# x sent ahead of the probabilities, a first stage re-dealt around an early scale of wc, and two probability buffers in the last stage

## The chip, the cores and the metric

The kernel runs on one core of one Trainium2 chip. The metric is the device time of one execution in microseconds (us). PE is TensorE, DVE VectorE, ACT ScalarE, POOL GpSimd and SP SyncE; a "q" behind a name is that engine's sequencer, which also issues its DMAs.

## The reference

Eight graphs of 1,024 nodes with 256 features pass through two layers. `adj` is 1 where two nodes are joined. For each layer `k`:

```python
q = jnp.einsum('bnd,fd->bnf', x, Wq[k]) + bq[k]
kk = jnp.einsum('bnd,fd->bnf', x, Wk[k]) + bk[k]
scores = jnp.einsum('bof,bif->boi', q, kk) / SCALE
scores = jnp.where(mask, -10000000000.0, scores)
attn = jax.nn.softmax(scores, axis=2)
attn = jnp.where(mask, 0.0, attn)
ctx = jnp.einsum('boi,bid->bod', attn, x)
ctx = jnp.einsum('bnd,ed->bne', ctx, Wc[k])
x = layer_norm(x + ctx, ln_g[k], ln_b[k])
```

with B, N, E, FF = 8, 1024, 256, 128 and `mask = adj == 0`.

## The kernel before

**Stages and steps.** Graphs go in four pairs. A pair is four stages (two graphs times two layers, stage s: side s % 2, layer s // 2), a stage eight steps t of one tile of 128 rows each; g = 8 s + t counts the steps of a pair. The first stage (p = 0, g = 0 to 7) has a loop and a schedule of its own; after it the body of a pair runs from g = 8 to 39, so that it also begins the first stage of the next pair.

**Numbers in halves.** Every operand of a product is scaled and split into two fp16 parts, high (made by ACT) and low (made by DVE: value times scale minus high), and a product is three matmuls: high by high, high by low, low by high. The scales are powers of two from the largest values: `weight_scale` makes those of the weights, after a "reach" (the largest sum over rows, spread over the partitions by a transpose on PE, L1145), `x_scale` and `graph_scale` those of x, after a "peak". They are chains of tiny DVE instructions (L850, L853, L856 and L881, L884, L887), each of which waits for the one before.

**One step.** PE makes the scores of tile g (L1178 to L1181), then the projection groups of this step (`groups_of`, L1082 and, for transposes of wqk, wc and x, L1117 and L1123), then the context of tile g - 3 (`LAG`, L1220 to L1222: probabilities times z, where z is x times wc). DVE masks the scores and takes the row minimum (L954), makes the low half of the probabilities of tile g - 1 (L970), the low halves of the projection groups (L816 for q and k, L828 for others), a chunk of x (L932), then the weights, y, the statistics of tile g - 4, and masks (`penalty`, L331: made from adj in advance). ACT first halves a chunk of x (L688), then the high halves of the groups, then the bias and exponential of tile g (L741, L744, into the bank `probs_ps`), then their high half (L762). SP sends each tile's halves through a DMA transpose (L462, into `landing`), which PE reads three steps later; then, in the same step, a halved chunk of x (L472, into `xT`). POOL normalises the tile that DVE gave statistics for (L587 to L601) and writes it to `nodes`. In the first stage POOL also makes the masks of even number.

**Order.** All engines run their streams in order; semaphores join them. `SCHEDULE` says at which step of a stage which group is made: z, q, k and a chunk number j, and 0 or 1 for this stage or the next. `HALVED` says at which step which chunk of the next stage's x is halved and sent. q(0), k(0) and z(0), z(1) need chunks 0 and 1, k(1) and q(1) chunks 2 and 3.

```python
SCHEDULE = [[("z", 2, 0)], [("z", 3, 0)], [("q", 1, 0)], [("q", 0, 1)], [("k", 0, 1)], [("z", 0, 1)], [("z", 1, 1)],
            [("k", 1, 1)]]
HALVED = {0: [0], 1: [1], 3: [2], 5: [3]}
def bank_free(n):
    return n - 3 if n < WIDE else n - 1
```

**Banks.** Groups are numbered n. The first `WIDE` go round four banks, those after it round two; group n waits on PE until `bank_free(n)` groups in the order of n have had their low half made (semaphore `proj_split`): beyond `WIDE` until those up to n - 2.

**First stage.** `AHEAD` are the groups made before step 0, `BEHIND` (reach, wc) come with step 0, `FIRST_SCHEDULE` gives the rest. The scale of wc is made in step 0, together with layer 1's, by `weight_scale(1, ...)`.

**End.** The last tile's probabilities go into `late_probs` (a part of adj_in), are turned by PE itself (L1198) and take the next to last tile's place in the order of context products (`tile_of`).

Of the kernel before, what the change touches and what calls it, by code (L numbers as in the profile page):

```python
# [28 lines left out]
def gnn_kernel(nc, x, adj, wq, bq, wk, bk, wc, ln_g, ln_b, out):  # L29
# [9 lines left out]
    P = 128  # L39
# [18 lines left out]
    SCHEDULE = [[("z", 2, 0)], [("z", 3, 0)], [("q", 1, 0)], [("q", 0, 1)], [("k", 0, 1)], [("z", 0, 1)], [("z", 1, 1)],  # L58
# [7 lines left out]
    FIRST_SCHEDULE = [[], [("z", 0, 0), ("z", 1, 0), ("peak", 1, 0)],  # L66
# [7 lines left out]
    FIRST_GROUPS = len(AHEAD + BEHIND)  # L74
# [31 lines left out]
    with ctx:  # L106
# [120 lines left out]
        sums_made = sem("sums_made")  # L227
        peak_made = sem("peak_made")
# [76 lines left out]
        EARLY_BY_POOL = 2 * TILES - 4  # L305
        EARLY = EARLY_BY_POOL // 2

# [51 lines left out]
        def groups_of(last, g):  # L359
            s, t = g // TILES, g % TILES  # L360
            made = stage_groups(last, s)
            first = [(kind, j, 0, len(AHEAD) + i) for i, (kind, j) in enumerate(BEHIND)] if g == 0 else []
            return first + [(kind, j, on, groups_ahead(last, s) + made.index((kind, j, on)))
                            for kind, j, on in scheduled(last, s, t)]
# [5 lines left out]
        W_UP_MADE = (3, 9)  # L370
        W_DONE = (6, 13)
        SPREAD = ("peak", "reach")

        def highs_with(p, last, s, n):
            first = [(kind, j, 0) for kind, j in AHEAD + BEHIND]
# [15 lines left out]
        def split_with(last, kind, j, s):  # L391

            if s == 0 and (kind, j) in AHEAD + BEHIND:
                return (AHEAD + BEHIND).index((kind, j)) + 1
# [4 lines left out]
        def halved_in(last, g):  # L399
# [3 lines left out]
            return [(j, s + 1) for j in HALVED.get(t, [])]  # L403
# [23 lines left out]
        def tile_of(last, u):  # L427

            return {LATE - 1: LATE, LATE: LATE - 1}.get(u, u) if last else u

# [3 lines left out]


# [9 lines left out]
        def _(sp):  # L445
# [30 lines left out]
            def step(p, last, g):  # L476
                s, t = g // TILES, g % TILES
                for side, j in stores_in(g) if last else []:
                    made = node_set(p, side)
                    if side == 1 and j == TILES // 2 - 1:  # L480
                        for i, a in enumerate((1, 0)):
                            sp.wait_ge(last_tiles_made, LATE_NORMS - 1 + i)
# [10 lines left out]
                if exists(p, last, g - 1) and not (last and g - 1 == LATE):  # L493
                    transpose(p, g - 1)
# [785 lines left out]
```

## Time and profile before

| | us |
|---|---|
| median of 3 runs | 709.62 |
| the runs | 709.07, 714.16, 709.62 |
| the profiled execution | 717.29 |
| its span | 715.5 |
| mean granted clock of TensorE in it | 0.994 |

The span is the time from the first to the last instruction in the trace; the profiled execution's own time is 1.8 us more. Busy time counts an instruction while it runs; "idle before" is the time that an engine stood still just before a group of instructions, and the name after the arrow is what released it. "issue" there means that nothing in the profile explains the wait.

### The profile page before, as it was taken

What the parts mean: (1) busy time and instruction counts of PE and PEld (TensorE: products, weight loads), DVE (VectorE), ACT (ScalarE), POOL (GpSimd) and SP (SyncE); (2) the same over time, 40 slices, a digit from 0 to 9 for tenths busy, and PEclk for the clock granted to TensorE, in tenths of its full rate; (3) what the DMA queues carried; (4) which work ended last, traced back from release to release, by engine and by line L of the source; (5) the groups of instructions that cost most, each with busy time, mean ns of one, the idle gap of its engine ahead of it and who ended that gap; (6) DMA issues with size and microseconds to landing.
All of it is one profiled execution on the core that took longest, in us unless ns stands there. A gap on an engine that the chain in (4) does not pass through costs nothing.

```text
span 715.5 us, 14761 instructions
## 1 busy us (share of the span) xinstructions
PE 691.6 (97%) x5113; PEld 504.0 (70%) x5113; DVE 633.8 (89%) x1293; ACT 515.7 (72%) x832; POOL 462.1 (65%) x806
## 2 busy tenths in 40 slices
PE   8799999999999999999899999999999999999996
PEld 7467667776777677677577677767677776777775
DVE  5899988999899898999689799899999889888887
ACT  4686788867777788877577678886767868776652
POOL 3646866666676566667556656667666666666676
PEclk9999999999999999999999999999999999999999
DMA  8694899788999798979889987998998986558564
GB/s 325 224 228 106 169 206 203 190 190 196 220 207 198 189 187 221 207 163 198 186 186 226 189 184 180 223 195 196 184 233 189 188 207 141 114 126 155 104 148 119
DMA packets 351298, 134.15 MB, mean 187 GB/s; under 512 B 325492, under 2 KB 342904, under 8 KB 351224
## 3 DMA queue, kind: packets, MB, share of 16 engines
q1 hardware_dynamic: 329968, 93.87, 64.2%
q10 hardware_dynamic: 21096, 38.81, 19.0%
q8 instruction: 41, 0.67, 0.4%
q0 software_dynamic: 160, 0.52, 0.2%
q14 instruction: 33, 0.27, 0.2%
HBM read 43.52 MB, written 8.39 MB: 73 GB/s over the span
## 4 chain that ended last, share of the span: by engine, by line
PE 87%; DVE 7%; issue 4%; ACT 2%; POOL 0%; POOLq 0%; DVEq 0%; ACTq 0%
PE proj_ps L1082 22%; PE ctx_ps L1220 14%; PE ctx_ps L1222 14%; PE ctx_ps L1221 14%; PE scores_ps L1179 7%; PE scores_ps L1181 7%; PE scores_ps L1178 7%; DVE masked_scores L954 2%; PE ctx_ps L1082 1%; DVE halves L970 1%; DVE penalty L331 1%; ACT probs_ps L744 0%; PE scores_ps L1228 0%; DVE y L1000 0%; DVE xT L828 0%
## 5 line engine op out<-in xcount | busy, mean ns | idle before, releaser
L1220 PE MATMUL ctx_ps<-z,landing 128*128 128x256 f16 x1024 | 279.3, 273 | 0.6 <-DVE y L1000 0.4
L1221 PE MATMUL ctx_ps<-z,landing 128*128 128x256 f16 x1024 | 279.1, 273 | 0.0
L1222 PE MATMUL ctx_ps<-z,landing 128*128 128x256 f16 x1024 | 279.1, 273 | 0.0
L954 DVE CUSTOM_DVE_ANT_0 masked_scores<-scores_ps,penalty 128x1024 f32<-128x1024 f32 x128 | 155.9, 1218 | 46.1 <-PE scores_ps L1181 42.4
L744 ACT ACTIVATE probs_ps<-masked_scores,exp_bias,minus_scale 128x1024 f32<-128x1024 f32 x127 | 153.5, 1208 | 4.2
L970 DVE SCALAR_TENSOR_TENSOR halves<-probs_ps,halves 128x1024 f16<-128x1024 f32 x127 | 154.9, 1220 | 0.0
L587 POOL TENSOR_TENSOR var_eps<-moments,eps 128x1 f32<-128x1 f32 x124 | 24.2, 195 | 176.5 <-DVE moments L1023 176.4
L762 ACT ACTIVATE halves<-probs_ps 128x1024 f16<-128x1024 f32 x127 | 130.0, 1024 | 4.0
L1220 PEld LDWEIGHTS ctx_ps<-z,landing 128*128 128x128 f16 x1024 | 100.2, 98 | 20.2 <-DVE y L1000 1.5
L1221 PEld LDWEIGHTS ctx_ps<-z,landing 128*128 128x128 f16 x1024 | 100.2, 98 | 17.8 <-issue 0.3
L1222 PEld LDWEIGHTS ctx_ps<-z,landing 128*128 128x128 f16 x1024 | 100.2, 98 | 11.7
L601 POOL TENSOR_TENSOR nodes<-centred,shift 128x256 f32<-128x256 f32 x124 | 94.9, 765 | 9.7
L1178 PE MATMUL scores_ps<-k_high,q_high 128*128 128x512 f16 x256 | 97.1, 379 | 1.1 <-DVE neg_max L954 0.7
L598 POOL TENSOR_TENSOR centred<-normed,gain 128x256 f32<-128x256 f32 x124 | 90.8, 732 | 9.7
L1179 PE MATMUL scores_ps<-k_low,q_high 128*128 128x512 f16 x256 | 97.0, 379 | 0.0
L1082 PE MATMUL proj_ps<-wcT_high,xT 128*128 128x256 f16 x488 | 90.1, 273 | 0.0
L652 ACT ACTIVATE proj_ps<-proj_ps,b_up 128x512 f32<-128x512 f32 x62 | 41.0, 661 | 60.6 <-PE proj_ps L1082 60.5
L1082 PE MATMUL proj_ps<-xT,wqk_high 128*128 128x512 f16 x248 | 74.6, 383 | 9.3 <-issue 8.5
L741 ACT ACTIVATE exp_bias<-neg_max,exp_scale 128x1 f32<-128x1 f32 x128 | 37.6, 294 | 62.9 <-DVE halves L970 53.8
L595 POOL TENSOR_TENSOR normed<-centred,rstd 128x256 f32<-128x256 f32 x124 | 76.5, 617 | 9.7
L592 POOL TENSOR_TENSOR centred<-y,moments 128x256 f32<-128x256 f32 x124 | 76.2, 614 | 0.0
L1181 PE MATMUL scores_ps<-k_high,q_low 128*128 128x512 f16 x256 | 76.1, 379 | 0.0
(137 smaller groups left out, 1033.9 us busy)
## 6 DMA issues: line engine op xcount, KB each, us to landing
adj_in<-in_adj ACTq DMA_DIRECT2D x48, 512.0 KB, 4.6
nodes<-in_x ACTq DMA_DIRECT2D x24, 256.0 KB, 3.5
out<-nodes ACTq DMA_DIRECT2D x24, 256.0 KB, 3.6
adj_in<-in_adj SPq DMA_DIRECT2D x8, 512.0 KB, 8.2
nodes<-in_adj SPq DMA_DIRECT2D x8, 512.0 KB, 8.1
nodes<-in_x SPq DMA_DIRECT2D x8, 256.0 KB, 7.7
landing<-halves SPq DMA_TRANSPOSE x127, 3.9
out<-nodes SPq DMA_DIRECT2D x7, 256.0 KB, 2.5
```

Source lines behind the costliest of these rows:

```text
L601: nc.gpsimd.tensor_tensor(nodes[node_set(p, s)][:, t, :], centred[:, :], shift[:, layer, :], ALU.add).then_inc(nodes_made, 1)
L744: nc.scalar.activation(late_probs if late else probs_ps[:, :], masked_scores[:, :], ACT.Exp, bias=exp_bias[:, r:r + 1], scale=minus_scale[ ...
L762: nc.scalar.activation(halves16[g % HALVES][:, 0, :], probs_ps[:, :], ACT.Identity, scale=UP).then_inc(highs16_made, 1)
L954: nc.vector.tensor_tensor_reduce(out=masked_scores[:, :], in0=scores_ps[:, :], in1=penalty[s % 2][:, t, :], scale=-1.0 / SCALE, scalar=3e3 ...
L970: nc.vector.scalar_tensor_tensor(out=halves16[r][:, 1, :], in0=probs_ps[:, :], scalar=UP, in1=halves16[r][:, 0, :], op0=ALU.mult, op1=ALU. ...
L1082: last = nc.tensor.matmul(ps, a, b, start=i == 0, stop=i == len(terms) - 1)
L1178: nc.tensor.matmul(ps, qh[:, rows], kh[:, cols], start=True, stop=False)
L1179: nc.tensor.matmul(ps, qh[:, rows], kl[:, cols], start=False, stop=False)
L1181: done = nc.tensor.matmul(ps, ql[:, rows], kh[:, cols], start=False, stop=True)
L1220: nc.tensor.matmul(ps, high, zz[:, i, 0, :], start=i == 0, stop=False)
L1221: nc.tensor.matmul(ps, high, zz[:, i, 1, :], start=False, stop=False)
L1222: done = nc.tensor.matmul(ps, low, zz[:, i, 0, :], start=False, stop=i == TILES - 1)
```

## The change

- **x ahead.** ACT halves a chunk in the step before the one `HALVED` names, after the exponential and before the high half of the probabilities (`halved_behind`). DVE makes that chunk's low half first in its step, before masking. SP sends it before the transpose of the probabilities. In `SCHEDULE` z of the next stage moves to t3 and t4, q(0) and k(0) to t5 and t6. `HALVED` is now one table for each layer; in layer 0 chunk 3 is halved at t4, not t5.
- **First stage.** The reach and scale of layer 0's wc are made alone before step 0 and wc is the last group of `AHEAD`; q(1) moves from `AHEAD` to step 3, ahead of two xT groups, z(0) and z(1) to steps 0 and 1. The sums of the second layer's weights move from DVE to ACT. POOL makes all eight even masks; DVE makes the odd ones at the steps of `ODD_MASKS`. `WIDE` becomes 17.
- **Last stage.** From the second tile of the last stage on, odd tiles' probabilities go to `late_probs`, even ones to `probs_ps` (`probs_of`), and the exponential waits for the low half of the tile before the last one only. `tile_of` is gone: the last tile comes last, and PE turns it after the context product of that step.

```diff
-    SCHEDULE = [[("z", 2, 0)], [("z", 3, 0)], [("q", 1, 0)], [("q", 0, 1)], [("k", 0, 1)], [("z", 0, 1)], [("z", 1, 1)],
+    SCHEDULE = [[("z", 2, 0)], [("z", 3, 0)], [("q", 1, 0)], [("z", 0, 1)], [("z", 1, 1)], [("q", 0, 1)], [("k", 0, 1)],
                 [("k", 1, 1)]]
-    HALVED = {0: [0], 1: [1], 3: [2], 5: [3]}
-    AHEAD = [("wqk", 0), ("xT", 0), ("xT", 1), ("xT", 2), ("xT", 3), ("q", 0), ("k", 0), ("k", 1), ("q", 1)]
-    BEHIND = [("reach", 0), ("wc", 0)]
-    FIRST_SCHEDULE = [[], [("z", 0, 0), ("z", 1, 0), ("peak", 1, 0)],
+    HALVED = ({0: 0, 1: 1, 3: 2, 4: 3}, {0: 0, 1: 1, 3: 2, 5: 3})
+    AHEAD = [("wqk", 0), ("xT", 0), ("xT", 1), ("xT", 2), ("xT", 3), ("q", 0), ("k", 0), ("k", 1), ("wc", 0)]
+    FIRST_SCHEDULE = [[("z", 0, 0)], [("z", 1, 0), ("reach", 0, 0), ("peak", 1, 0)],
                       [("z", 2, 0), ("z", 3, 0), ("wqk", 1, 0), ("wc", 1, 0)],
-                      [("xT", 0, 1), ("xT", 1, 1)], [("xT", 2, 1), ("xT", 3, 1)], [("q", 0, 1), ("k", 0, 1)],
-                      [("z", 0, 1), ("z", 1, 1)], [("k", 1, 1)]]
+                      [("q", 1, 0), ("xT", 0, 1), ("xT", 1, 1)], [("xT", 2, 1), ("xT", 3, 1)], [("z", 0, 1), ("z", 1, 1)],
+                      [("q", 0, 1), ("k", 0, 1)], [("k", 1, 1)]]
...
-        EARLY_BY_POOL = 2 * TILES - 4
-        EARLY = EARLY_BY_POOL // 2
+        EARLY = TILES
+        ODD_MASKS = {0: 1, 1: 3, 2: 5, 3: 7, 5: 13, 6: 15, 8: 9, 9: 11}
...
+        def step_behind(p, g):
+            return (p, g + 1) if g + 1 < STEPS + TILES else (p + 1, TILES)
+
+        def halved_behind(p, g):
+
+            q, h = step_behind(p, g)
+            return [(q, j, of) for j, of in halved_in(q == PAIRS - 1, h)] if q < PAIRS else []
...
-        def tile_of(last, u):
-
-            return {LATE - 1: LATE, LATE: LATE - 1}.get(u, u) if last else u
...
+        def probs_of(last, g):
+
+            return late_probs if last and g > STEPS - TILES and g % 2 else probs_ps[:, :]
...
+                for j, of in halved_in(last, g):
+                    turn_x(p, last, of, j)
                 if exists(p, last, g - 1) and not (last and g - 1 == LATE):
                     transpose(p, g - 1)
-                for j, of in halved_in(last, g):
-                    turn_x(p, last, of, j)
...
-                for j, of in halved_in(last, g):
-                    halve_x(p, of, j)
-                if p > 0 or g > 0:
-                    projections(p, groups_of(last, g))
+                projections(p, groups_of(last, g))
...
-                    if g > 0 and not late:
+                    if g > 0:
-                        act.wait_ge(lows16_made, p * STEPS + g)
+                        act.wait_ge(lows16_made, p * STEPS + g - (last and g > STEPS - TILES))
...
+                for of_p, j, of in halved_behind(p, g):
+                    halve_x(of_p, of, j)
...
+            nc.scalar.activation(magnitudes[:, :], wqk_in[:, 1].rearrange("p m d -> p (m d)"), ACT.Abs,
+                                 accum_out=sums[:, 1:2]).then_inc(later_sums_made, 1)
+            nc.scalar.activation(magnitudes[:, :], wc_in[:, 1].rearrange("p a d -> p (a d)"), ACT.Abs,
+                                 accum_out=sums[:, L + 1:L + 2]).then_inc(later_sums_made, 1)
...
+            projections(0, False, AHEAD_GROUPS[FIRST_Q:FIRST_Q + 1])
+            dve.wait_ge(weights_spread, 2)
+            nc.vector.tensor_reduce(out=reach[:, L:L + 1], in_=probs_ps[:, 0:P], axis=AX.X,
+                                    op=ALU.max).then_inc(reach_made, 1)
+            dve.wait_ge(reach_made, 2)
+            weight_scale(W_DONE[0], slice(L, L + 1), None, 0)
+            projections(0, False, AHEAD_GROUPS[FIRST_Q + 1:])
...
+                for j, of in halved_in(last, g):
+                    halve_x(p, of, j)
                 if exists(p, last, g):
...
                 projections(p, last, groups_of(last, g))
-                for j, of in halved_in(last, g):
-                    halve_x(p, of, j)
```

## Rows read from the trace of the kernel before

**Rows 1.** The page: span, and busy us of each engine (share), instructions.

```profile
span 715.5 us, 14761 instructions
...
PE 691.6 (97%) x5113; PEld 504.0 (70%) x5113; DVE 633.8 (89%) x1293; ACT 515.7 (72%) x832; POOL 462.1 (65%) x806
```

**Rows 2.** The waits: who waited for whom, us in total, times, longest.

```profile
POOL qk_up L538 <- DVE x_down L889: 30.6, 3, 14.5
...
PE proj_ps L1082 <- issue: 8.5, 9, 3.4
...
PE ctx_ps L1082 <- DVE wcT_low L828: 3.6, 1, 3.6
```

**Rows 3.** Timeline of PE at the longest wait: start, us, what [idle before].

```profile
342.79 1.01 PE L1082 MATMUL proj_ps<-xT,wqk_high 128*128 128x512 f16 x2 [3.37 <-issue]
```

**Rows 4.** Timeline of DVE in a step ahead of that wait.

```profile
329.14 1.23 DVE L954 CUSTOM_DVE_ANT_0 masked_scores<-scores_ps,penalty 128x1024 f32<-128x1024 f32 x1 [0.53 <-PE scores_ps L1181]
...
332.02 0.92 DVE L932 SCALAR_TENSOR_TENSOR x_halves<-nodes,x_up,x_halves 128x512 f16<-128x512 f32 x1
```

**Rows 5.** Timeline of SP's queue in the same step.

```profile
333.31 1.45 SPq L472 DMA_TRANSPOSE xT<-x_halves  x1
```

**Rows 6.** The tile xT as SP sends it, all 56 issues.

```profile
DMA to landing us min/median/max: 2.9/4.5/9.4
```

**Rows 7.** Windows: length, busy us (instructions) by engine, granted clock, DMA share, GB/s.

```profile
28.30:32.60 4.30, 4.30 (x26) 3.27 (x27) 3.63 (x6) 1.97 (x6) 1.39 (x1) 0.63 0.38 126
...
340.00:345.00 5.00, 2.21 (x6) 0.87 (x7) 1.94 (x3) 0.34 (x1) 2.64 (x4) 0.71 1.22 206
345.00:350.00 5.00, 5.00 (x36) 3.35 (x35) 2.93 (x9) 3.80 (x6) 0.35 (x2) 0.95 0.24 56
```

**Rows 8.** Timeline of PE: the first scores of two steps that follow each other.

```profile
200.85 0.38 PE L1178 MATMUL scores_ps<-k_high,q_high 128*128 128x512 f16 x1
...
206.08 0.38 PE L1178 MATMUL scores_ps<-k_high,q_high 128*128 128x512 f16 x1
```

**Rows 9.** Timeline of DVE in the first stage.

```profile
6.31 0.15 DVE L850 TENSOR_SCALAR reach<-reach 128x1 f32<-128x1 f32 x1
...
23.68 0.81 DVE L850 TENSOR_SCALAR reach<-reach 128x3 f32<-128x3 f32 x1
...
25.67 0.97 DVE L856 TENSOR_SCALAR w_up<-reach_exponent 128x3 int32<-128x3 int32 x1
...
41.63 1.21 DVE L954 CUSTOM_DVE_ANT_0 masked_scores<-scores_ps,penalty 128x1024 f32<-128x1024 f32 x1
...
42.78 1.21 DVE L970 SCALAR_TENSOR_TENSOR halves<-probs_ps,halves 128x1024 f16<-128x1024 f32 x1
```

**Rows 10.** Timeline of POOL in the first stage.

```profile
18.37 3.65 POOL L331 TENSOR_SCALAR penalty<-adj_in 128x1024 bf16<-128x1024 int32 x1
21.99 7.70 POOL L331 TENSOR_SCALAR penalty<-nodes 128x1024 bf16<-128x1024 int32 x2
```

**Rows 11.** Timeline of PE in step 3 of the first stage, and tile 4's first scores.

```profile
39.66 1.32 PE L1123 MATMUL proj_ps<-ident,nodes 128*128 128x128 f32 x8 [0.84 <-DVE wqk_low L828]
...
43.43 0.38 PE L1178 MATMUL scores_ps<-k_high,q_high 128*128 128x512 f16 x1
```

**Rows 12.** Lines of DVE by form: count | busy us, mean ns | idle before.

```profile
L828 DVE SCALAR_TENSOR_TENSOR z<-proj_ps,z 128x512 f16<-128x512 f32 x61 | 41.4, 681 | 0.9 <-ACT z L657 0.9
...
L331 DVE TENSOR_SCALAR penalty<-nodes 128x1024 bf16<-128x1024 int32 x6 | 6.2, 1055 | 0.0
```

**Rows 13.** Lines of ACT by form.

```profile
L688 ACT ACTIVATE x_halves<-nodes,x_up 128x512 f16<-128x512 f32 x56 | 39.9, 713 | 0.4 <-POOL nodes L601 0.3
```

**Rows 14.** Timeline of DVE: masking of the last two tiles.

```profile
694.29 1.23 DVE L954 CUSTOM_DVE_ANT_0 masked_scores<-scores_ps,penalty 128x1024 f32<-128x1024 f32 x1 [0.26 <-ACT probs_ps L744]
...
698.43 1.23 DVE L954 CUSTOM_DVE_ANT_0 masked_scores<-scores_ps,penalty 128x1024 f32<-128x1024 f32 x1 [0.71 <-ACT probs_ps L744]
```

**Rows 15.** Timeline of PE: the turn of the last tile.

```profile
701.41 1.09 PE L1198 MATMUL proj_ps<-ident,adj_in 128*128 128x128 f32 x8 [1.30 <-ACT adj_in L744]
```

More of the change, by code:

```diff
@@ L391, in split_with @@
         def split_with(last, kind, j, s):
-            if s == 0 and (kind, j) in AHEAD + BEHIND:
-                return (AHEAD + BEHIND).index((kind, j)) + 1
+            if s == 0 and (kind, j) in AHEAD:
+                return AHEAD.index((kind, j)) + 1
             made_in = s if (kind, j, s) in stage_groups(last, s) else s - 1
@@ L1185, in step @@
                         pe.wait_ge(proj_split, p * PAIR_GROUPS + bank_free(n))
-                        pe.wait_ge(sums_made, 3)
-                        spread_reach(bank(n), 0, [sums[:, c:c + 1] for c in range(1, 2 * L)], proj_made)
+                        pe.wait_ge(later_sums_made, 2)
+                        spread_reach(bank(n), 0, [sums[:, c:c + 1] for c in range(1, 2 * L, L)], proj_made)
                     elif kind == "peak":
@@ L1191, in step @@
                         projection(p, last, kind, j, of, n)
+                u = g - LAG
+                if exists(p, last, u):
+                    if u % TILES == 0:
+                        pe.wait_ge(proj_split, p * PAIR_GROUPS + split_with(last, "z", 3, u // TILES))
+                    if u >= 2:
+                        pe.wait_ge(y_made, p * STEPS + (u - 1))
+                    zz, ps = z[u // TILES % 2], ctx_ps[u % 2][:, 0:D]
+                    late = last and u == LATE
+                    if not late:
+                        pe.wait_ge(transposed[u % RING], 16 * ((p * STEPS + u) // RING + 1))
+                    for i in range(TILES):
+                        if late and i % (TILES // 2) == 0:
+                            pe.wait_ge(late_lows, i // (TILES // 2) + 1)
+                        high, low = halvesT[u % RING][:, i, :], halvesT[u % RING][:, TILES + i, :]
+                        nc.tensor.matmul(ps, high, zz[:, i, 0, :], start=i == 0, stop=False)
+                        nc.tensor.matmul(ps, high, zz[:, i, 1, :], start=False, stop=False)
+                        done = nc.tensor.matmul(ps, low, zz[:, i, 0, :], start=False, stop=i == TILES - 1)
+                    done.then_inc(ctx_made, 1)
                 if last and g == LATE + 1:
@@ L1200, in step @@
                         done.then_inc(late_turned, 1)
-                u = g - LAG
-                if exists(p, last, u):
-                    tile = tile_of(last, u)
-                    if u % TILES == 0:
-                        pe.wait_ge(proj_split, p * PAIR_GROUPS + split_with(last, "z", 3, u // TILES))
-                    if u >= 2:
-                        pe.wait_ge(y_made, p * STEPS + (u - 1))
-                    zz, ps = z[u // TILES % 2], ctx_ps[u % 2][:, 0:D]
-                    late = last and tile == LATE
-                    if not late:
-                        pe.wait_ge(transposed[tile % RING], 16 * ((p * STEPS + tile) // RING + 1))
-                    for i in range(TILES):
-                        if late and i % (TILES // 2) == 0:
-                            pe.wait_ge(late_lows, i // (TILES // 2) + 1)
-                        high, low = halvesT[tile % RING][:, i, :], halvesT[tile % RING][:, TILES + i, :]
-                        nc.tensor.matmul(ps, high, zz[:, i, 0, :], start=i == 0, stop=False)
-                        nc.tensor.matmul(ps, high, zz[:, i, 1, :], start=False, stop=False)
-                        done = nc.tensor.matmul(ps, low, zz[:, i, 0, :], start=False, stop=i == TILES - 1)
-                    done.then_inc(ctx_made, 1)
             pe.wait_ge(constants, 2)
@@ L1250, in _ @@
             pe.wait_ge(biases_laid, 1)
-            for group in AHEAD_GROUPS[FIRST_Q:]:
+            for group in AHEAD_GROUPS[FIRST_Q:FIRST_Q + 2]:
+                projection(0, False, *group)
+            pe.wait_ge(sums_made, 2)
+            pe.wait_ge(tops_made, 1)
+            spread_reach(probs_ps, 0, [sums[:, L:L + 1]], weights_spread)
+            for group in AHEAD_GROUPS[FIRST_Q + 2:]:
                 projection(0, False, *group)
```

144 lines of the change are left out of this document (72 added, 72 removed).

## The prediction

> **What bounds the kernel now.** I read the page first, then the waits, then windows and the timelines of the two places where PE stands still. The page gives PE 691.6 us busy out of a span of 715.5, DVE 633.8, ACT 515.7 [rows 1]. So only what moves PE's last instruction can move the time, and PE's idle time is 715.5 - 691.6 = 23.9 us in all, a good part of it before the first loads arrive and after the last product. DVE at 89% is close behind: wherever its work is bunched, it takes over.
>
> The waits name where PE stands [rows 2]. Nine times, 8.5 us together, a q or k projection waits for something that the profile does not name. It is the turned x: xT is read by exactly these groups, and its landing is a DMA transpose from SP. The longest is 3.37 us, before q of the next stage [rows 3]. In that place the chunk was halved on DVE at 332.02 [rows 4], issued by SP at 333.31 [rows 5], and PE went on at 342.79; the shortest, median and longest way from such an issue to its landing are 2.9, 4.5 and 9.4 us [rows 6]. After that stop the granted clock is 0.71 and 0.95 in two windows of 5 us [rows 7]: (0.29 + 0.05) x 5 = 1.7 us of lost clock. Second, in the first stage PE waits 3.6 us for the split of wc [rows 2] and then runs at 0.63 of full clock for 4.3 us [rows 7], 0.37 x 4.3 = 1.6 us more. Third, near the end it waits 1.30 us for the last tile's exponentials [rows 15].
>
> **Against which time.** The profiled execution took 717.29 us, its span 715.5; the median of the three runs is 709.62, the slowest 714.16. The difference, 717.29 - 709.62 = 7.7 us, I put down to the x waits, the one kind that depends on how long DMAs take: 8.5 + 1.7 = 10.2 us of them in the profile, so about 2.5 in the median run. That is a choice; nothing shown splits it otherwise.
>
> **Part 1, x ahead of probabilities.** Three moves. ACT halves the chunk one step earlier, between its exponential and the high halves of the probabilities; DVE's half comes before the masking of a step instead of after its other work (332.02 against 329.14 in one step, 2.9 us earlier [rows 4]); SP sends it before the probabilities. And z of the next stage moves to t3 and t4 of a stage, q and k(0) to t5 and t6, so that chunk 1, halved at t1, is wanted at t4, not at t3. A step is 5.23 us (206.08 - 200.85) [rows 8]. A landing of 9.4 us instead of 4.5 costs 4.9 more, and chunk 1 gains 2.9 + 5.2 = 8.1: all nine waits go, -10.2 us of the profile, -2.5 of the median. k(1) stays at t7 and gains 2.9 alone; its waits are the short ones. What it costs: on SP the transposes of probabilities queue behind one more issue of 1.45 us [rows 5], but that is issued while DVE masks and makes the low half (1.15 us from start to start, and 1.21 less an overlap of 0.08, so 1.13 [rows 9]), before the probabilities are ready: nothing. ACT's halving, 0.71 us [rows 13], now stands before the high halves and DVE's low half waits for those; DVE has 1.15 us of masking in between, which covers it. That cover is gone if x is late: in the second layer ACT waits there for POOL's nodes, and behind it the high halves, the low halves, and DVE's masking. Zero, with rival C as its bound.
>
> **Part 2, the first stage.** Removed: two sums on DVE, moved to ACT, some 1.9 us, and POOL takes two masks of 3.85 us each [rows 10] from DVE; POOL has room, it later waits 14.5 us for DVE [rows 2]. DVE's masks 9 and 11 move to steps 8 and 9. The 3.6 us wait for wc goes with its clock. Added: a spread on PE, a reduction on DVE, and a second chain of three tiny instructions each waiting for the one before. Alone such an instruction takes 0.15 us; in the profile, while POOL masked from 21.99 to 29.69, three of them filled the time from 23.68 to 25.67 + 0.97 = 26.64, 2.96 us [rows 9, 10]. The early chain comes at about 18.4, the start of POOL's second mask, 3.65 us long [rows 10]: so it costs 0.5 us free and 2.9 held up. I take the latter; all splits of k and wc stand behind it, and the first scores with them.
>
> The Trainium skill (SBUF - State Buffer, "Who interferes with whom") has DVE's two-port instructions and GpSimd share one port pair that is locked for a whole instruction. The trace agrees as far as it goes (0.97 against 0.15 us). By it a free chain would be no choice at all.
>
> What decides is step 3. There the change puts three groups: q(1) (n 17), xT(0) (18), xT(1) (19). From n = 17 on only two banks serve, and group n waits for the split of n - 2. So xT(1) waits for the low half of q(1), which DVE makes in the same step, after masking tile 3 and the low half of tile 2; the context product of tile 0 and the next scores queue behind xT(1) on PE, and ACT's exponential behind its high half. Before, both xT groups needed only wqk and wc of the step before. Call M3 the start of masking tile 3, 41.63 before [rows 9]. PE began tile 4's scores at 43.43, 1.8 us after [rows 11]. Now: M3 + 1.15 + 1.13 (masking, low half [rows 9]) + 0.68 (q's low half, by z's [rows 12]) + 0.1, and then one xT group (0.57) and the product: the two groups and the product took 43.43 - 39.66 = 3.77 [rows 11], so 3.2. That is M3 + 6.2: 4.4 us later than before at an equal M3, with the same work left.
>
> M3 itself, by DVE's queue. Masking of tile 0 starts at 21.9 with a free chain, 23.7 with a held-up one; 3.7 us to tile 1's (masking, the z split, whose high half ACT makes first, a penalty). The step of tile 1 holds masking, low half, z, the reach reduction with its chain (0.5 to 2.9), the scale of graph 1, and a penalty, 1.06 us on these slots at the mean [rows 12]: 5.9 to 8.8. Tile 2's: masking, low half, four splits at 0.68, a penalty: 5.7 to 6.3. Low end 37.2, high end 42.4. As POOL's masks follow one another from 18.37 to 29.69 [rows 10], I stay near the upper end: 41.1, 0.5 before the old. So PE is 4.4 - 0.5 = 3.9 us later; from 0.0 (37.2) to 5.2 (42.4). Steps 4 to 7 are then PE's own and give nothing back. If the waits in step 3, about 3 us long, bring the clock down as 3.6 did, another 1.7.
>
> **Part 3, the last stage.** With one buffer the exponential waits for the low half before it, and masking to masking takes 698.43 - 694.29 = 4.14 us [rows 14], more than PE needs for scores and context (5.23 less a projection of 1.31). With two that link is gone; the last scores are masked as they come, and the last tile's turn comes a product later, so PE's 1.30 us [rows 15] go. Against it: the odd tiles' low halves now read both inputs from SBUF, as halving x does, which took 0.92 us in one place for 512 elements against 0.68 from a bank [rows 4, 12], up to 0.5 us for 1,024, of which some reaches tile 29's transpose and PE. I take -1.1, from -1.5 to 0.
>
> **Sum.** In the profile's terms: 717.3 - 10.2 + 3.9 - 1.1 = 709.9. From the median: 709.62 - 2.5 + 3.9 - 1.1 = 709.9. (They agree by the choice above.) Predicted: 709.9 us.
>
> **The rivals.** A, the forecast: what x and the tail give, step 3 takes; 709.9, from 707 to 712. Chance 0.62.
> B: DVE's early chain runs free and the first stage does not lose: M3 at 37.2, PE even; some 1.0 us more as DVE no longer lags afterwards: 709.6 - 2.5 - 1.1 - 1.0 = 705.0. For it: DVE loses four masks and two sums there. Against: POOL's rows. 0.22.
> C, the other side: x before masking becomes the loop. 4.14 + 0.71 + 0.92 = 5.8 us against a step of 5.23 [rows 4, 8, 13, 14]. Over 56 halved chunks (two in a row, then a step off) 0.5 x 56 = 28 us if nothing is caught up: 738. It decides only if DVE cannot recover in the steps between, that is, if its lag passes the 2.6 us of PE's context product. DVE's 11% idle speaks against. With a part of it, 718. 0.05.
> D, the change does not do what it says: landings are late for want of DMA time and stay late: 709.6 + 3.9 - 1.1 = 712.4. Against: 8.1 us of head start. 0.11.
> The Trainium skill (TensorE: Matmul & The Clock Gate, "Part 1: The HAM clock gate") says that the clock falls after idle stretches. The trace shows it after 3.6 and 3.37 us, and not after 1.30; I leave that drop out of the sum.
>
> **How the numbers follow.** About 1% (7.1 us: below 702.5, above 716.7) is what a measurement can tell from no change. No case's centre but C's lies beyond. Faster takes B with the full gain at the tail and more x waits in the ordinary runs than I gave: 0.08. Slower takes C: 0.05. Same 0.87. The range reaches to B and to A with a drop of the clock and D: 704.5 to 714.
>
> **What would show it.** Right: no x waits before q and k(1); in step 3 PE idle for 2 to 4 us before the second xT group, released by q's low half; tile 4's scores at 46 to 49 us; no 1.3 us wait at the end. Wrong: tile 4's scores at or before 43.4 (B), or masking that waits for x's halves in every stage and steps above 5.3 us (C), or q waits as before (D).

## The result, and the profile after

| | before | after |
|---|---|---|
| median | 713.81 us (9 runs, 709.07 to 720.89) | 707.13 us (9 runs, 705.58 to 707.87) |
| the profiled run's span | 715.5 | 705.0 |

The ratio is 0.9919, with a 95% interval from 0.9897 to 0.9940: 0.8% faster. The forecast of 709.9 us against 709.62 was, in effect, "no change"; the kernel moved. Note the new time of before: the median of three runs was 709.62; with more runs, on several chips, it is 712.5 to 714.6. The forecast's first step rested on that number.

The page of the kernel after, against [rows 1]: PE has 2.7 us less busy time and 7.8 us less idle time.

```profile
span 705.0 us, 14771 instructions
...
PE 688.9 (98%) x5113; PEld 503.8 (71%) x5113; DVE 629.9 (89%) x1295; ACT 511.5 (73%) x836; POOL 488.3 (69%) x808
```

Its waits, against [rows 2]: engine, tile and line waited for, then us in total, times, longest. The row "PE proj_ps <- issue", the x waits, is gone. Three waits of the first stage are there instead, and ACT once waits for POOL's nodes before halving.

```profile
DVE x_halves L949 <- ACT x_halves L705: 18.4, 41, 1.3
...
PE proj_ps L1173 <- DVE peak L860: 2.4, 1, 2.4
PE proj_ps L1142 <- DVE q_low L833: 2.2, 1, 2.2
...
ACT x_halves L705 <- POOL nodes L615: 1.4, 1, 1.4
...
PE proj_ps L1101 <- DVE wqk_low L845: 1.1, 1, 1.1
```

The tile xT in the kernel after, against [rows 6]: the median way from SP's issue to the landing is 0.9 us shorter and the longest 2.6.

```profile
DMA to landing us min/median/max: 2.7/3.6/6.8
```

**Where the time went.** PE is the bound, so the start of a tile's first scores on PE is the clock to read by. A small table from the two timelines (us; g is the step of a pair, counted on over all pairs):

| g | before | after | after - before |
|---|---|---|---|
| 0 | 19.77 | 19.40 | -0.4 |
| 3 | 37.36 | 35.20 | -2.2 |
| 4 | 43.43 | 46.72 | +3.3 |
| 10 | 77.81 | 80.40 | +2.6 |
| 19 | 126.32 | 127.36 | +1.0 |
| 64 | 368.91 | 362.58 | -6.3 |
| 120 | 664.30 | 654.98 | -9.3 |
| end of span | 715.5 | 705.0 | -10.5 |

Read as differences: the first stage loses 3.3 us by tile 4. 2.3 of them are back by g = 19, 1.06 of it because two of before's x waits lie in that stretch. From there to g = 120 the kernel gains 10.4, and the tail gives 1.1. The profiled execution of before, 717.29 us, is slower than its median, so these 10.5 us are more than the 6.7 between the medians.

**Part 2 on PE.** Timeline of PE in the first stage, kernel after: start, us, instruction, [idle before]. The last line is tile 4's first scores, against 43.43 in [rows 11].

```profile
28.61 0.29 PE L1173 MATMUL proj_ps<-ident,peak 128*128 128x128 f32 x1 [2.45 <-DVE peak L860]
...
37.81 0.61 PE L1101 MATMUL proj_ps<-xT,wqk_high 128*128 128x512 f16 x2 [1.15 <-DVE wqk_low L845]
...
41.94 0.66 PE L1142 MATMUL proj_ps<-ident,nodes 128*128 128x128 f32 x4 [2.23 <-DVE q_low L833]
...
46.72 0.38 PE L1197 MATMUL scores_ps<-k_high,q_high 128*128 128x512 f16 x1
```

The second xT group (41.94) stands 2.23 us for q's low half, which is where and why the prediction put it. Timeline of DVE: the three instructions of the early reach chain, one of the later chain, the masking of tile 3, and q's low half.

```profile
18.16 0.15 DVE L866 TENSOR_SCALAR reach<-reach 128x1 f32<-128x1 f32 x1
18.35 0.15 DVE L869 TENSOR_SCALAR reach_exponent<-reach 128x1 int32<-128x1 int32 x1
18.53 0.15 DVE L872 TENSOR_SCALAR w_up<-reach_exponent 128x1 int32<-128x1 int32 x1
...
30.55 0.94 DVE L872 TENSOR_SCALAR w_up<-reach_exponent 128x2 int32<-128x2 int32 x1
...
38.93 1.21 DVE L972 CUSTOM_DVE_ANT_0 masked_scores<-scores_ps,penalty 128x1024 f32<-128x1024 f32 x1
...
41.21 0.68 DVE L833 TENSOR_TENSOR q_low<-proj_ps,q_high 128x512 f16<-128x512 f32 x1
```

The early chain took 0.5 us, not 2.9. Masking of tile 3 began at 38.93, not at 41.1. Two windows, as in [rows 7]: the granted clock fell to 0.62 and 0.66.

```profile
28.30:32.70 4.40, 4.09 (x17) 2.36 (x18) 4.07 (x18) 2.65 (x4) 4.40 (x2) 0.62 0.83 171
42.00:47.00 5.00, 5.00 (x30) 3.80 (x31) 2.95 (x6) 3.23 (x5) 3.25 (x1) 0.66 1.20 209
```

### The profile page after: what moved, and what is told of

The parts are those of the page before. It is cut to its first block, busy times and chain, and to the rows that moved or that the text cites. A ratio compares the mean times of both kernels' runs of the same rounds, so it can differ in the third digit from the quotient of the medians.

```text
span 705.0 us, 14771 instructions
## 1 busy us (share of the span) xinstructions
PE 688.9 (98%) x5113; PEld 503.8 (71%) x5113; DVE 629.9 (89%) x1295; ACT 511.5 (73%) x836; POOL 488.3 (69%) x808
## 4 chain that ended last, share of the span: by engine, by line
PE 91%; DVE 4%; POOL 3%; issue 1%; ACT 1%; POOLq 0%; DVEq 0%; ACTq 0%
PE proj_ps L1101 23%; PE ctx_ps L1231 15%; PE ctx_ps L1229 15%; PE ctx_ps L1230 15%; PE scores_ps L1197 7%; PE scores_ps L1200 7%; PE scores_ps L1198 7%; POOL normed L609 1%; POOL centred L612 1%; POOL nodes L615 1%; DVE halves L981 0%; PE scores_ps L1246 0%; POOL rstd L604 0%; POOL centred L606 0%; PE ctx_ps L1101 0%
## 5 line engine op out<-in xcount | busy, mean ns | idle before, releaser
L757 ACT ACTIVATE probs_ps<-masked_scores,exp_bias,minus_scale 128x1024 f32<-128x1024 f32 x124 | 149.9, 1208 | 4.1
L981 DVE SCALAR_TENSOR_TENSOR halves<-probs_ps,halves 128x1024 f16<-128x1024 f32 x124 | 151.1, 1219 | 0.0
L601 POOL TENSOR_TENSOR var_eps<-moments,eps 128x1 f32<-128x1 f32 x124 | 28.2, 227 | 145.4 <-DVE moments L1030 145.4
L775 ACT ACTIVATE halves<-probs_ps 128x1024 f16<-128x1024 f32 x124 | 125.6, 1013 | 2.1
L615 POOL TENSOR_TENSOR nodes<-centred,shift 128x256 f32<-128x256 f32 x124 | 90.3, 728 | 9.7
L1101 PE MATMUL proj_ps<-wcT_high,xT 128*128 128x256 f16 x496 | 92.2, 275 | 0.0
L604 POOL TENSOR_TENSOR rstd<-var_eps,minus_half 128x1 f32<-128x1 f32 x124 | 79.5, 642 | 9.7
L609 POOL TENSOR_TENSOR normed<-centred,rstd 128x256 f32<-128x256 f32 x124 | 78.0, 629 | 9.7
L606 POOL TENSOR_TENSOR centred<-y,moments 128x256 f32<-128x256 f32 x124 | 82.7, 667 | 0.0
```

The source lines that it names most:

```text
L757: nc.scalar.activation(probs_of(last, g), masked_scores[:, :], ACT.Exp, bias=exp_bias[:, r:r + 1], scale=minus_scale[:, i:i + 1], accum_ou ...
L775: nc.scalar.activation(halves16[g % HALVES][:, 0, :], probs_of(last, g), ACT.Identity, scale=UP).then_inc(highs16_made, 1)
L981: nc.vector.scalar_tensor_tensor(out=halves16[r][:, 1, :], in0=probs_of(last, g - 1), scalar=UP, in1=halves16[r][:, 0, :], op0=ALU.mult, o ...
L1101: last = nc.tensor.matmul(ps, a, b, start=i == 0, stop=i == len(terms) - 1)
```

## The experiments

Kernels sent together share the runs of the kernel before: 713.5 us (17 runs) for the first two groups, 712.5 (11 runs) for e10, e12, e13 and e7, 714.6 (17 runs) for e14 and e15. Ratios are to the runs of before beside them, with the 95% interval.

### One part at a time

**e1**: before with part 1 alone (the halving and sending ahead, and the order of groups).

> The kernel before with part 1 alone: x halved and sent ahead, z of the next stage at t3 and t4, q(0) and k(0) at t5 and t6. Theory (x waits are all of the gain and more, the new first stage takes some 2 us back): no wait of PE for x, steps of 5.21 us, the time 706 us, about 1 us under the changed kernel, and runs within 1 us of each other. Rival (the gain comes from the first or last stage): 711 us or more.

706.6 us (6 runs), ratio 0.989 [0.986, 0.992]. No x wait is left; landings 2.7/3.7/6.1. Part 1 alone gives 7 us, and the whole change no more.

**e2**: before with part 3 alone.

> The kernel before with part 3 alone: two buffers for probabilities in the last stage, the last tile turned later. Theory: from tile 120's scores to the end 50.0 us instead of 51.2, so 1.1 us under the kernel before, 712.7 us with its wide spread. Rival (the tail hides it): no difference from 120's scores to the end.

713.5 us (12 runs, 710.3 to 719.5), ratio 0.999 [0.996, 1.002]. As a time this says nothing: the kernel has 11 x waits in its trace, and its runs spread over 9 us (e1, without x waits, over 2.3). In its trace the stretch from g = 120 to the end is 50.1 us, against 51.2 before and 50.0 after.

**e3**: the changed kernel with part 2 undone.

```diff
-    AHEAD = [("wqk", 0), ("xT", 0), ("xT", 1), ("xT", 2), ("xT", 3), ("q", 0), ("k", 0), ("k", 1), ("wc", 0)]
-    FIRST_SCHEDULE = [[("z", 0, 0)], [("z", 1, 0), ("reach", 0, 0), ("peak", 1, 0)],
+    AHEAD = [("wqk", 0), ("xT", 0), ("xT", 1), ("xT", 2), ("xT", 3), ("q", 0), ("k", 0), ("k", 1), ("q", 1)]
+    BEHIND = [("reach", 0), ("wc", 0)]
+    FIRST_SCHEDULE = [[], [("z", 0, 0), ("z", 1, 0), ("peak", 1, 0)],
...
-        ODD_MASKS = {0: 1, 1: 3, 2: 5, 3: 7, 5: 13, 6: 15, 8: 9, 9: 11}
```

> The changed kernel with the first stage of the kernel before (part 2 undone). Theory (part 2 costs PE 3.3 us at tile 4's scores, of which about 1.2 are given back by tile 19): tile 4's scores at 43.4 us, the time 705.0 us, 2.1 under the changed kernel's 707.1. Rival (the lost time in step 3 is covered later): 707.1 or more.

706.03 us, ratio 0.989 [0.986, 0.992]. Tile 4's scores start at 43.02 (after: 46.72), but at g = 19 only 1.6 us of the 3.7 are left (125.78 against 127.36; against e9, whose profile has no fall of the clock, 2.6 at tile 4 and 0.5 at g = 19), and 0.7 to 1.1 of the median (706.68 in a second measurement of the changed kernel, e9 below, and 707.13). So part 2 as it stands costs about 1 us. The intervals of e3 and the changed kernel overlap; the traces give the sign.

### What part 1's gain consists of

**e5**: the order of groups alone.

```diff
-    SCHEDULE = [[("z", 2, 0)], [("z", 3, 0)], [("q", 1, 0)], [("q", 0, 1)], [("k", 0, 1)], [("z", 0, 1)], [("z", 1, 1)],
+    SCHEDULE = [[("z", 2, 0)], [("z", 3, 0)], [("q", 1, 0)], [("z", 0, 1)], [("z", 1, 1)], [("q", 0, 1)], [("k", 0, 1)],
```

> The kernel before with the order of groups alone: z of the next stage at t3 and t4, q(0) and k(0) at t5 and t6; x is halved and sent as before. Theory (chunk 1 was late for q(0) at t3, chunk 3 for k(1) at t7, each mends one): no wait at t3, the waits of k(1) at t7 stay, 3 to 6 us in all, the time 709 to 711 us, still spread. Rival (the order alone does it): no waits, 706 us.

717.4 us (10 runs, 709.8 to 722.6), ratio 1.000 [0.996, 1.004]: nothing. In its profile, of the slowest of the ten runs, the q waits are gone, those of k(1) at t7 stay, and another kind comes up. Timeline of PE in e5: a context product waits for the transpose of the probabilities.

```profile
362.56 0.37 PE L1220 MATMUL ctx_ps<-z,landing 128*128 128x256 f16 x1 [4.51 <-DMA landing<-halves]
```

**e6**: halving and sending ahead alone, with the new `HALVED` table, groups in the old order (two of its edits, on SP and on ACT).

```diff
+                for j, of in halved_in(last, g):
+                    turn_x(p, last, of, j)
                 if exists(p, last, g - 1) and not (last and g - 1 == LATE):
                     transpose(p, g - 1)
-                for j, of in halved_in(last, g):
-                    turn_x(p, last, of, j)
...
+                for of_p, j, of in halved_behind(p, g):
+                    halve_x(of_p, of, j)
```

> The kernel before with the halving and the sending alone ahead; the order of groups as before. Theory: k(1)'s waits go with 2.9 us of head start, q(0) at t3 is still caught by a landing of more than 7 us now and then; and steps 8 to 10 of the first pair take 12.5 us instead of 11.1, since ACT waits there for POOL's nodes before the high halves. 706.5 to 709 us. Rival (sending first does nothing without the order): waits as before, 713 us.

706.6 us, ratio 0.989 [0.985, 0.993] (4 runs), no x wait. It is all of part 1's gain. The step and more that chunk 1 gains by the order of groups (5.2 of the prediction's 8.1 us) was not needed.

**e14**: e6, but SP sends x behind the probabilities, as before.

> The kernel before with the masks' second half on DVE halved and queued ahead as in e6, but SP sends x behind the step's probability transposes, as before. If a send of x lands late because it stands in SP's queue behind a transpose of probabilities, the landings stay as before (median about 4.5 us, longest 7 to 9), part of the x waits comes back, and the kernel takes 709 to 713 us. If it is the earlier halving on DVE and ACT that took the waits away, the landings no longer matter: no x waits and 706.6 us, as e6.

715.6 us (12 runs), ratio 1.0015 [0.999, 1.004]. All of the gain is gone. Its waits, and its landings of xT:

```profile
PE proj_ps L1091 <- issue: 8.3, 7, 1.6
...
DMA to landing us min/median/max: 2.8/4.6/8.4
```

So the earlier halving on ACT and DVE is worth nothing by itself. What counts is that SP's queue has x ahead of the transpose of the probabilities: 715.6 - 706.6 = 9.0 us (8.7 by the two ratios, each to the runs of before beside it).

That swap does two things at once. SP's queue runs in order, and the transpose of the probabilities waits there for their low half, which DVE makes behind the masking; a send of x behind it waits along. Timelines of DVE and SP, first e14, then after: x's low half, the masking of the same step, the send of x.

```profile
331.95 0.75 DVE L941 SCALAR_TENSOR_TENSOR x_halves<-nodes,x_up,x_halves 128x512 f16<-128x512 f32 x1 [0.72 <-ACT x_halves L697]
332.62 1.22 DVE L965 CUSTOM_DVE_ANT_0 masked_scores<-scores_ps,penalty 128x1024 f32<-128x1024 f32 x1
...
336.73 1.32 SPq L481 DMA_TRANSPOSE xT<-x_halves  x1
```

```profile
322.39 0.73 DVE L949 SCALAR_TENSOR_TENSOR x_halves<-nodes,x_up,x_halves 128x512 f16<-128x512 f32 x1
323.05 1.21 DVE L972 CUSTOM_DVE_ANT_0 masked_scores<-scores_ps,penalty 128x1024 f32<-128x1024 f32 x1
...
323.16 1.23 SPq L486 DMA_TRANSPOSE xT<-x_halves  x1
```

The send starts 4.11 us behind the start of masking in e14 and 0.11 in after. Over all 56 sends the medians are 4.08 us in before [rows 4, 5 show one], 4.06 in e14 and 0.11 in e6 and after. So in e14 x was ready, and its send came no earlier than before. The swap starts the send 4.0 us sooner and also shortens the way to the landing, by 0.9 us at the median. e14 takes back both, and no run has the earlier start without the shorter landing. By an estimate from the trace of before either alone would nearly do: its longest x wait is 3.37 us, less than 4.0, and e15 below has short landings with the old starts.

**e10**: before, with ACT's loads of a step issued behind the next step's exponential. The reason for it: in before, x lands late most of all where ACT issues a load of adj (512 KB) within 0.8 us of SP's send.

```diff
+                while held_back:
+                    transfers(*held_back.pop(0))
...
-                    transfers(p, g)
+                    held_back.append((p, g))
```

> The kernel before; only ACT's DMA issues of a step (stores, loads of x and adj) are moved to the next step, behind its exponential, some 3.7 us later. x is halved and sent when it was. Theory (a send of x that starts within 0.5 us of an adj load takes 5 to 9 us to land, one with none beside it 3 to 4.7; the waits of PE are made by that meeting, and sending ahead escapes it): landings of x at most 7 us, median near 4, x waits under 3 us together instead of 8 to 9, the time 708 to 710.5. Rival (only the head start counts): landings and waits as before, 713.5.

723.5 us (715.3 to 731.7), ratio 1.011 [1.005, 1.017]: slower. Its waits, and the tile xT:

```profile
PE proj_ps L1086 <- issue: 11.7, 6, 4.5
...
DMA to landing us min/median/max: 2.8/4.5/10.5
```

Moving the load away from the send does not help. It is issued 1.4 us ahead of the send now (0.45 behind it in before, by the medians), and the longest landing is longer, 10.5 us. In the changed kernel the load is 1.4 us ahead of the send too, so that distance is not what shortens the landings there. The theory of a coincidence of issues fell.

**e15**: before, with the load itself made small. The later pairs' masks are then made from values left in the buffers; every other instruction keeps its size.

```diff
-                    act.dma_start(adj_slot[r], adj_v[2 * (p + 1) + n // TILES, n % TILES]).then_inc(adj_arrived[r], 16)
+                    act.dma_start(adj_slot[r][:, 0:P], adj_v[2 * (p + 1) + n // TILES, n % TILES][:, 0:P]).then_inc(adj_arrived[r], 16)
```

> The kernel before with ACT's 48 loads of adj cut to 128 of their 1,024 columns, so that the later pairs' masks are made from values left in the buffers: that part of the computation is changed, every instruction keeps its size except these loads. If the load's traffic beside the sends makes the long landings, the landings of x stay under 5 us, the x waits shrink to almost nothing, and the time is 705 to 706 us. If the order of SP's queue alone makes them, the waits stay (11 or so, 8 us together) and the time is that of before, about 713 us.

705.6 us, ratio 0.985 [0.982, 0.989]. One x wait of 0.30 us is left, with SP's queue in the old order. Timeline of PE, and the tile xT:

```profile
84.98 0.59 PE L1082 MATMUL proj_ps<-xT,wqk_high 128*128 128x512 f16 x2 [0.30 <-issue]
...
DMA to landing us min/median/max: 2.9/4.3/6.6
```

So with the old start of the send, smaller loads are enough to take the waits away; with the big loads, the swap on SP's queue is (e6). The long landings fit one cause that needs both: a send that stands behind a transpose of probabilities, while a big load runs beside that transpose. A transpose of probabilities is still under way at nearly every send of x: in before it was issued 1.7 us earlier and has 2.1 us to go, in after 3.1 us earlier with 0.6 to go (medians). The landings of the 56 sends, by what ACT issued within 2 us of them (mean, longest, number; sends beside some other transfer alone, 12 to 15 in each kernel, are left out):

| landing of x, us | only a load of adj | that and another transfer | no transfer |
|---|---|---|---|
| before | 6.6, 7.6 (9) | 5.7, 9.4 (15) | 3.5, 4.7 (17) |
| e14 (x behind) | 6.3, 8.4 (12) | 5.0, 7.0 (12) | 3.4, 4.9 (20) |
| after (x ahead) | 3.9, 5.6 (18) | 5.4, 6.8 (9) | 3.0, 4.1 (14) |
| e15 (x behind, small load) | 3.8, 5.1 (8) | 4.9, 6.3 (15) | 3.5, 4.7 (18) |

A send beside a load of adj alone takes 3 us more than one with no transfer where x stands behind, and 0.3 to 0.9 more where the load is small or x goes ahead. Where another transfer runs too, the order of SP's queue hardly shows (5.0 to 5.7 against 5.4). How the DMA engines divide themselves between the two queues stays open; no run looked into it.

### What part 1 costs

e1, e3, e6 and e14 have two new waits of PE in the steps behind the first stage. Timeline of PE in e6:

```profile
72.88 0.39 PE L1187 MATMUL scores_ps<-k_high,q_high 128*128 128x512 f16 x1 [0.85 <-DVE neg_max L965]
...
79.02 0.39 PE L1187 MATMUL scores_ps<-k_high,q_high 128*128 128x512 f16 x1 [0.74 <-DVE neg_max L965]
```

The two steps from g = 8 to 10 take 12.5 us there, 11.1 before.

**e12**: e6 with one chunk (chunk 1 of the first pair, g = 9) halved and sent late as before.

> x halved and sent ahead in the old order of groups and the old first stage, but chunk 1 of the first pair in step 9 halved and sent as in the kernel before. Theory (with the old first stage DVE is 5 us behind PE's scores in step 8, and every us that halving adds ahead of masking goes to PE; there the rival that x before masking becomes the loop is true): scores of tile 8 to 10 in 11.1 to 11.6 us instead of 12.5, the time 1 us under x ahead alone, 705.6. Rival (POOL's nodes set it): 12.5 us still, 706.6.

705.7 us against e6's 706.6; the two steps take 11.6 us and one wait of 0.85 is left. In the trace 0.9 us are back. x ahead of the masking therefore costs 1.4 us, in the one place where DVE is 4 to 5 us behind PE's scores: rival C's mechanism, in its small form. (What e12 takes back is DVE's halving and, in e6, a wait of 1.08 us before it for ACT's half; it does not part the two.) In the changed kernel, with its other deal of masks, the two steps take 80.40 - 69.76 = 10.6 us and neither wait is there.

### The first stage

**e4**: the changed kernel, with q(1) in step 2 ahead of the second layer's weights.

```diff
-                      [("z", 2, 0), ("z", 3, 0), ("wqk", 1, 0), ("wc", 1, 0)],
-                      [("q", 1, 0), ("xT", 0, 1), ("xT", 1, 1)], [("xT", 2, 1), ("xT", 3, 1)], [("z", 0, 1), ("z", 1, 1)],
+                      [("z", 2, 0), ("z", 3, 0), ("q", 1, 0), ("wqk", 1, 0), ("wc", 1, 0)],
+                      [("xT", 0, 1), ("xT", 1, 1)], [("xT", 2, 1), ("xT", 3, 1)], [("z", 0, 1), ("z", 1, 1)],
```

> The changed kernel with q(1) in step 2, between z(3) and wqk(1), instead of step 3. Theory (in step 3 PE waits for q's low half because the second xT group needs the bank of q, two banks only): the wait of 2.2 us and the clock drop after it go, tile 4's scores at 42 to 43.5 us instead of 46.7, the time 703.5 to 704.5. Rival (DVE's bunched work in steps 1 to 3 sets it, whatever the banks): tile 4's scores within 1 us of 46.7, the time 706.5 to 707.5.

704.07 us (703.6 to 704.8), ratio 0.986 [0.983, 0.988]. Tile 4's scores start at 42.17, 4.6 us earlier than in the changed kernel, and the wait for q_low is gone. Against e9, which has no fall of the clock, it is 3.5 us. It was the place of q(1) on the two banks that cost the time.

**e7**: q(1) ahead of step 0, behind wc.

```diff
-("k", 0), ("k", 1), ("wc", 0)]
+("k", 0), ("k", 1), ("wc", 0), ("q", 1)]
```

> The changed kernel with q(1) back ahead of step 0, behind wc. Theory (what costs is a third group in step 3 on two banks, not that q is made in the stage): tile 4's scores at 42.5 to 44 us, no wait for q's low half, 704 to 705 us; a little more than with q in step 2, for masking of tile 0 starts 1 us later. Rival: 706.7 us as the changed kernel.

702.73 us (702.2 to 703.1), ratio 0.984 [0.981, 0.988]: the fastest of all, 4.4 us below the changed kernel (4.0 below e9). Tile 4's scores start at 41.73. Both are better than was expected of it. With wc early and q(1) ahead of step 0, part 2 is a gain of 3.3 us over e3 (3.0 by the ratios), not a loss.

**e8**: e4 with the spread of graph 1's peak in step 2.

> The changed kernel with q(1) in step 2, and the spread of graph 1's peak in step 2 after tile 2's scores instead of in step 1 before them. Theory (PE waits 2.4 us for DVE's peak while it could make scores that are ready, and the clock falls after it): the wait falls to under 1 us, masking of tile 2 starts 1 us sooner, 1 to 2 us under q(1) in step 2 alone, 702 to 703 us; if the clock stays up, 1.7 more. Rival (DVE's queue sets the steps): 704 us as with q(1) alone.

703.48 us, e4's 704.07 within the runs' spread. The 2.4 us wait for the peak goes, and a wait of 2.1 us for DVE's bound turns up at 35.2. PE waits in any case for DVE, which is busy there. The forecast of 702 to 703 us with a wait under 1 us was missed.

**e13**: e4 with 16 useless matmuls on PE while it waits for the peak.

```diff
+                if p == 0 and s == 0:
+                    for _ in range(16):
+                        nc.tensor.matmul(bank(n)[:, P:2 * P], ident[:, :], ident[:, :], start=True, stop=True)
```

> The changed kernel with q(1) in step 2, and 16 matmuls without use while PE waits for graph 1's peak in step 1. Theory (the wait of 2.4 us is what brings the clock down at 28 us, and 3.4 us at half clock cost up to 1.7): no fall there, 702.4 to 703.5 us. Rival (DVE's queue takes back what a faster PE wins, or the clock falls for the waits after it): 704.1 us as without.

703.77 us; e4 703.6 to 704.8. Windows of 30 to 34 us, e4 first, then e13: the clock is 0.77 in the one and 1.00 in the other.

```profile
30.00:34.00 4.00, 4.00 (x27) 2.80 (x26) 3.73 (x14) 1.65 (x3) 3.86 (x5) 0.77 0.90 237
```

```profile
30.00:34.00 4.00, 4.00 (x33) 2.96 (x31) 3.73 (x14) 1.97 (x5) 3.98 (x3) 1.00 1.08 234
```

Yet tile 4's scores start at 42.17 and 42.34, and the time lies between the theory's 703.5 and the rival's 704.1. DVE's busy time is 3.73 in both: a slower clock cost nothing that shows, while DVE set the pace. The added matmuls are not free either: with them the spread of the peak starts at 29.74 instead of 28.50, and tile 2's scores at 29.85 instead of 28.74.

**e9**: the changed kernel once more.

> The changed kernel itself, to stand beside the others on one chip. 707 us if chips do not differ; 1.1 us above the one with the old first stage and 3.1 above the one with q(1) in step 2, if those differences are of the kernels.

706.68 us, ratio 0.990 [0.987, 0.993]. Timeline of PE in e9: the gaps are those of the profile after.

```profile
28.93 0.29 PE L1173 MATMUL proj_ps<-ident,peak 128*128 128x128 f32 x1 [2.45 <-DVE peak L860]
...
35.13 0.39 PE L1197 MATMUL scores_ps<-k_high,q_high 128*128 128x512 f16 x1 [1.13 <-DVE neg_max L972]
...
38.13 0.60 PE L1101 MATMUL proj_ps<-xT,wqk_high 128*128 128x512 f16 x2 [1.52 <-DVE wqk_low L845]
...
42.51 0.66 PE L1142 MATMUL proj_ps<-ident,nodes 128*128 128x128 f32 x4 [2.48 <-DVE q_low L833]
...
45.62 0.38 PE L1197 MATMUL scores_ps<-k_high,q_high 128*128 128x512 f16 x1
```

Windows of e9 for the same two stretches: no fall of the clock at all.

```profile
28.30:32.70 4.40, 3.77 (x29) 2.85 (x30) 4.10 (x15) 3.37 (x6) 4.40 (x2) 1.00 0.91 198
42.00:47.00 5.00, 4.49 (x35) 3.55 (x36) 2.83 (x7) 3.23 (x5) 3.68 (x1) 1.00 1.09 288
```

## Why the prediction was right and wrong, step by step

**Against which time: this step failed.** It took 717.29 - 709.62 = 7.7 us, the profiled run less the median of three, as the part of the x waits that an ordinary run does not have, and left 2.5 us for part 1. Two of the three runs of before were among the fastest that this kernel has; over 9 to 17 runs it takes 712.5 to 714.6. The x waits in ordinary runs are 714.6 - 705.6 = 9.0 us by e15, and 713.5 - 706.6 = 6.9, plus the 1.4 that e6 pays for them, by e6. So they cost nearly what the profile showed (8.5 of idle and the clock). With 8.5 in place of 2.5, and before at 713.5, the same sum gives 713.5 - 8.5 + 3.9 - 1.1 = 707.8, 0.7 above the result; that it comes so near is partly luck, for part 1 as a whole gave 6.9 (e1) and part 2 cost about 1, not 3.9 (e3). The term for the clock was too large too: the trace has the granted clock at half, 1.2 GHz, from 342.1 to 345.5, and PE was still waiting until 342.79, so the loss is 2.7 x 0.5 = 1.4 us, not 1.7. The text called the split a choice; it should have carried both ends of it, 2.5 and 10.2, into the range and into the chance of "faster".

**Part 1's mechanism: right in what goes, incomplete in why.** All nine x waits went. The prediction took the head start from DVE's halving (2.9 us) and from the later groups (5.2 us). Neither does it alone: in e14 x is halved early and its send starts no sooner, and e5 has the later groups and no gain. The head start needs the third move, SP's order, to which the prediction gave no us of its own: with it the send starts 4.0 us sooner. The same move shortened the landing, which the prediction held as given, by 0.9 us at the median. Which of the two is worth how much is not shown. Rival D (they stay late) did not occur.

**"Zero" for x ahead of the masking: wrong by 1.4 us with the old first stage** (e6, e12), and about right in the changed kernel. The bound by rival C was named with its condition, a lag of DVE of more than 2.6 us. This condition holds in one place, steps 8 to 10 of the first pair (lag 4.0 us: scores at 66.72, masking at 70.75 before; 4.9 us a step later in e6; and a chunk in each step), and not in the mean over the kernel by which it was dismissed.

**Part 2, step 3: right.** From masking of tile 3 to tile 4's scores the prediction counted 6.2 us. In e9 it is 45.62 - 39.51 = 6.1; in the profile after 46.72 - 38.93 = 7.8, and the 1.7 more are the clock's (0.34 x 5 = 1.7 in the second window). The stall for q_low is 2.2 and 2.5 us; 2 to 4 were given. Tile 4's scores came at 46.7 and 45.6, 46 to 49 was given.

**Part 2, M3: mis-sized by 2.2 us.** 38.93 and 39.51 instead of 41.1, above all because the early chain ran free (0.5, not 2.9 us): tile 0 was masked at 21.88, not at 23.7. This and the clock's fall, left out of the sum, cancelled: 3.3 us late at tile 4 against 3.9.

**"Steps 4 to 7 are then PE's own and give nothing back": nearly right, but the steps behind them do, and the sum left that out.** At g = 8 the changed kernel is still 3.0 us late (69.76 against 66.72). At g = 19 it is 1.0, and 1.06 of the difference are x waits of before. e3, which has no x waits, shows it better: the changed kernel is 3.4 us behind it at g = 8 and 1.6 at g = 10 and at g = 19. In those two steps e3's PE waits for DVE, which is behind; the late start of the new first stage is spent where PE waits anyway. So part 2 costs about 1 us of the time, not 3.9.

**Part 3: right by the trace**, -1.1 forecast; 51.17 us from g = 120 to the end before, 50.03 after. No time shows it apart from the noise (e2). The turn of the last tile no longer waits 1.30 [rows 15]; PE's one stop is 0.54 us for y:

```profile
690.92 0.28 PE L1229 MATMUL ctx_ps<-z,landing 128*128 128x256 f16 x1 [0.54 <-DVE y L1008]
```

## What to carry to other kernels

A profiled run that is slower than the median of three runs does not tell which of its waits the others lack; keep a wait's full size as one end of the range until more runs, or a kernel without its cause, say otherwise. Before moving work to make a transfer earlier, look at what stands ahead of it in the same queue, what that waits for, and what load runs beside it: here the order of two lines on one queue was worth 9 us, and the halving a step earlier nothing without it. A group that must take turns on two banks stalls PE by DVE's whole lag if its split stands behind masking; put it where its split is made in DVE's slack (e4, e7).

## What the runs showed of the hardware

- **A DMA transpose behind another, beside a load.** 3.5 us on the mean with nothing beside it, 6.6 beside a 512 KB load alone when it is issued 1.7 us behind another transpose on its queue, 3.9 when 3.1 us behind one (table above; beside a load and another transfer 5.7 and 5.4).
- **A send that is ready waits for the one ahead of it in its queue.** In e14 the low half of x was made at 331.95 and its send started at 336.73, behind the transpose of the probabilities; in after the send starts at the median 0.03 us after the low half ends.
- **The clock and the gaps.** Gaps of 2.45, 1.1, 1.5 and 2.5 us went with no fall of the granted clock in e9, and the same gaps (2.45, 1.15 and 2.23 us in the profile after) with two falls, to 0.62 and 0.66 in those windows, that is, from the full level of 2.4 GHz to 1.2 GHz for a part of each. The Trainium skill (TensorE: Matmul & The Clock Gate, "Part 1: The HAM clock gate") ties the clock to how idle the engine has been. These runs don't contradict it, but the length of one gap in a profile was not enough to forecast a fall.
- **Tiny DVE instructions beside a POOL mask.** The early chain ran at 0.15 us each while POOL, by the trace, had been masking since 18.19 (for 3.66 us); the chain of before took 0.81 to 1.12 us each beside such a mask [rows 9]. The later chain shows both: 0.17 us, then 0.88 and 0.94. Three more, from 32.31 to 32.71, took 0.15 us each beside a mask that POOL had begun at 29.45 (3.63 us long). The Trainium skill (SBUF - State Buffer, "Who interferes with whom") has the two engines lock a shared port pair for whole instructions; the trace agrees where the tiny instructions took 0.81 to 1.12 us, and not where they took 0.15 beside a mask. POOL's times are rough, so what differs there is open.
- **Idle time understates a wait.** From g = 19 to 120 the kernel after gains 10.4 us; the x waits there were 7.4 us of idle. The scores products that stand before each of these waits start every 0.22 us and are drawn 0.38 long, so a matmul's drawn end hides some 0.16 us of each of the seven waits in that stretch, 1.1 in all, and the clock's part is 1.4 (above): 7.4 + 1.4 + 1.1 = 9.9 of the 10.4. That is worked out, not measured apart, and 0.5 us stay unexplained.
